# Loads of an image queued between the stores of the image they replace, in the convolution behind a windowed attention

## The chip, the cores and the metric

The kernel runs on one core of a Trainium2 chip. The metric is device time in microseconds (us) of one execution, as the median of several. The engines are TensorE (PE; PEld is its weight load), VectorE (DVE), ScalarE (ACT), GpSimd (POOL) and SyncE (SP). In this kernel SP does no arithmetic: it issues the DMA transfers, in the order of its program, and the 16 DMA engines of the core move the data.

## What is computed

Two layers on x of shape 32 x 112 x 112 x 96 in float32 (images, rows, columns, channels):

```python
# layer 0: shifted window attention (7x7 windows, shift 3, 3 heads)
x = x + attention(groupnorm(x), qkv_w, qkv_b, proj_w, proj_b, bias_table)
# layer 1: depthwise 5x5 convolution as a gate
g = groupnorm(x)
conv = lax.conv_general_dilated(g, kernel5x5, (1, 1), 'SAME', feature_group_count=96)
x = x + (conv * alpha + bias) * g + g
```

The group norm has 32 groups of 3 channels and is taken over an image.

## The kernel before

The program has two phases. The attention phase goes through the images window column by window column, and leaves its result, image by image, in a DRAM tensor `y_patch`, with the rows of scale and shift of the second group norm in `rows_dram`. The change leaves this phase alone. The convolution phase then reads `y_patch` back, one image at a time, and writes `out`.

**Layout of an image in the convolution.** An image lies in one SBUF tile `y_img[u]` of 128 partitions; there are two of them, u = n % 2 for image n. The partitions form `PR` = 4 row groups of `PC` = 32. Row group r (partitions 32r to 32r + 31) holds the image rows that are r modulo 4 (shifted by the halo of 2), and a partition of it holds one column of a patch 32 columns wide, of which 28 are output columns; `NWB` = 4 such patches lie side by side along the free dimension, and `NB` = 28 rows of each residue. So:

- `load(n, u, r)` at L1201 is one DMA: 32 partitions, 44,544 bytes contiguous in each.
- `load_rows(n, u)` at L1196 is one DMA of 128 partitions with 1,152 bytes each, the scale and shift rows.
- `store(n, u, r)` at L1210 is four DMAs, one for each patch: 28 partitions, and in each 28 separate pieces of 96 floats (384 bytes). Each adds 16 to the semaphore `out_stored[r]` when it has landed.

**Compute of an image.** For 24 groups g of four channels, ACT normalises into `z` (L1258, four instructions a group, 96 an image), PE convolves with banded matrices (L1281), DVE adds 1 and multiplies by z (L1311), and POOL (for 16 groups) or DVE (for 8) adds the product into `y_img[u]` in place (L1290). ACT begins an image when the four loads and the rows of it have landed (`y_in[u]`).

**What sets the order of the transfers.** SP runs one program. For image n it waits until DVE and POOL have finished all adds (`added_dve`, `added_pool`, in `finish`), issues the 16 store DMAs, then the rows and the four loads of image n + 2 into the same buffer. Each load waits for `out_stored[r]`, since it overwrites what the store of row group r reads. There is no other wait between them:

```python
def finish(n, u):
    sp.wait_ge(added_dve, 1 + len(DVE_ADDS) * (n + 1))
    sp.wait_ge(added_pool, 2 + len(POOL_ADDS) * (n + 1))
    for r in range(PR):
        store(n, u, r)
```

The last two images have stores and no loads behind them. All transfers of this phase go through one queue, SP's, which feeds the same DMA engines in order of issue.

Of the kernel before, what the change touches and what calls it, by code (L numbers as in the profile page):

```python
# [19 lines left out]
NI, H, W, C = 32, 112, 112, 96  # L20
# [21 lines left out]
PR, PC = 4, 32  # L42
OC = PC - KS + 1
NB, NWB = H // PR, W // OC
# [28 lines left out]
def attention_then_conv(nc, x, qkv_w, qkv_b, proj_w, proj_b, bias_win, taps, alpha, bias, masks, eye, group, out):  # L73
# [7 lines left out]
    with ctx:  # L81
# [3 lines left out]
        def sem(name):  # L85
            return ctx.enter_context(nc.semaphore(name))
# [19 lines left out]
        def sems(name, count):  # L106
# [21 lines left out]
        z_ready, conv_done, gated, added_dve, added_pool, out_stored = (  # L128
            sem("z_ready"), sem("conv_done"), sem("gated"), sem("added_dve"), sem("added_pool"),
            [sem(f"out_stored{r}") for r in range(PR)])  # L130

        phase_b = ExitStack()
        with phase_b:  # L133
# [65 lines left out]
            def y_count(n, j, u):  # L199
                if u == 0:  # L200
                    return 16 * ROW_PIECES * (NW // 2 * n + (j >> 1) + 1)

                return 16 * ROW_PIECES * ((NW // 2 + NW // 4) * n + ((j + 1) >> 1) + ((j + 1) >> 2))
# [959 lines left out]
        with phase_c:  # L1163
# [21 lines left out]
            @block.sync  # L1185
            def _(sp):

                for i in range(4):
                    if i >= 2:
                        sp.wait_ge(band_copied[i % 2], i // 2)  # L1190
                    sp.dma_start(y_img[i % 2][:, 0:MC * C],
                                 band_dram[i // 2, :, MC * (i % 2):MC * (i % 2) + MC, :].rearrange("p m c -> p (m c)")
                                 ).then_inc(band_in[i % 2], 16)

                def load_rows(n, u):
                    sp.dma_start(rows[u][:, :, :].rearrange("p s c -> p (s c)"),  # L1196
                                 rows_dram[bass.ds(n + 1, 1), :, :].rearrange("a p c -> (a p) c")).then_inc(y_in[u], 16)

                def load(n, u, r):

                    sp.dma_start(y_img[u][PC * r:PC * r + PC, :],  # L1201
                                 y_patch[bass.ds(n + 1, 1), r, :, :, :, :].rearrange("a w b v c -> (a w) (b v c)")
                                 ).then_inc(y_in[u], 16)

                def store(n, u, r):
                    img = y_img[u][:, :].rearrange("p (b w c) -> p b w c", w=NWB, c=C)
                    row = (r + PR - HALO) % PR
                    b0 = 0 if r >= HALO else 1
                    for wb in range(NWB):
                        sp.dma_start(out[bass.ds(n, 1), row::PR, OC * wb:OC * wb + OC, :].rearrange("a b w c -> w (a b) c"),  # L1210
                                     img[PC * r + HALO:PC * r + HALO + OC, b0:b0 + NB, wb, :]).then_inc(out_stored[r], 16)


                sp.wait_ge(y_stored[0], y_count(NI - 1, NW - 2, 0))
                sp.wait_ge(y_stored[1], y_count(NI - 1, NW - 1, 1))
                sp.wait_ge(rows_stored, 16 * BORDER * (NI + 1))
                for u in range(2):
                    sp.wait_ge(band_copied[u], 2)
                    load_rows(u, u)
                    for r in range(PR):  # L1220
                        load(u, u, r)

                def finish(n, u):
                    sp.wait_ge(added_dve, 1 + len(DVE_ADDS) * (n + 1))
                    sp.wait_ge(added_pool, 2 + len(POOL_ADDS) * (n + 1))
                    for r in range(PR):
                        store(n, u, r)

                with sp.Fori(0, NI // 2 - 1) as k:
                    for u in range(2):  # L1230
                        n = 2 * k + u
                        finish(n, u)
                        load_rows(n + 2, u)
                        for r in range(PR):
                            sp.wait_ge(out_stored[r], 16 * NWB * (n + 1))
                            load(n + 2, u, r)
                for u in range(2):
                    finish(NI - 2 + u, u)
                for r in range(PR):
                    sp.wait_ge(out_stored[r], 16 * NWB * NI)  # L1240

# [142 lines left out]
```

## Time and profile before

| | us |
|---|---|
| median of 3 runs | 8734.3 |
| lowest, highest | 8708.98, 8743.65 |
| the profiled execution, its own time | 8720.33 |
| its span in the trace | 8718.5 |
| of it the convolution phase, from its first issued load (6767) to the end | about 1952 |
| of that from the first store (6855.6) to the stores of image 30 (8640.7) | 1785.1 |

The time outside the span is 1.8 us. The page gives the busy share of each engine, once over the whole span and once in 40 slices of 218 us. The convolution is what the last nine slices or so show: there the digits of PE and DVE fall, and the digit of the DMA rises from 2 to 8. In answers about a stretch, the DMA share is the mean over the 16 engines and GB/s is what they moved. The records of one DMA engine may overlap, and a packet counts where it starts, so that a short stretch can show a share above 1. "SPq" rows are SP's DMA issues: start, time until the last one of the group was issued, count. An issue takes SP longer when the queue ahead of it has no room.

### The profile page before, as it was taken

What the parts mean: (1) busy time and instruction counts of PE and PEld (TensorE: products, weight loads), DVE (VectorE), ACT (ScalarE), POOL (GpSimd) and SP (SyncE); (2) the same over time, 40 slices, a digit from 0 to 9 for tenths busy, and PEclk for the clock granted to TensorE, in tenths of its full rate; (3) what the DMA queues carried; (4) which work ended last, traced back from release to release, by engine and by line L of the source; (5) the groups of instructions that cost most, each with busy time, mean ns of one, the idle gap of its engine ahead of it and who ended that gap; (6) DMA issues with size and microseconds to landing.
All of it is one profiled execution on the core that took longest, in us unless ns stands there. A gap on an engine that the chain in (4) does not pass through costs nothing. (4 is left out here: it accounts for less than half of the span.)

```text
span 8718.5 us, 343377 instructions
## 1 busy us (share of the span) xinstructions
PE 7835.1 (90%) x115691; PEld 6526.6 (75%) x115691; DVE 6170.4 (71%) x11808; ACT 5828.4 (67%) x10835; POOL 5255.3 (60%) x4155
## 2 busy tenths in 40 slices
PE   7999999999999999999999999999997677777776
PEld 5877777777777777777777777777786566676665
DVE  6888887887888888788778787788886344444443
ACT  5666666666666666666666666666665777787776
POOL 4666666666666666666666666666665444555444
PEclk9999999999999999999999999999998888988888
DMA  4322222222222222222222222223233788888887
GB/s 124 82 77 77 77 78 74 76 77 76 76 77 78 77 77 77 74 78 76 76 74 77 75 78 75 76 74 78 77 78 96 164 186 178 182 179 183 183 187 152
DMA packets 1097641, 879.52 MB, mean 101 GB/s; under 512 B 958885, under 2 KB 981976, under 8 KB 1091844
## 3 DMA queue, kind: packets, MB, share of 16 engines
q1 hardware_dynamic: 1092868, 850.63, 40.6%
q8 instruction: 668, 10.94, 0.5%
q0 software_dynamic: 3584, 13.69, 0.4%
q14 instruction: 521, 4.27, 0.2%
HBM read 509.56 MB, written 355.49 MB: 99 GB/s over the span
## 5 line engine op out<-in xcount | busy, mean ns | idle before, releaser
L548 ACT ACTIVATE k_sb<-psum,b_keys 32x392 f32<-32x392 f32 x2048 | 1144.3, 581 | 1176.9 <-PE psum L936 1125.7
L1281 PE MATMUL psum<-z,band 128*64 128x112 f32 x24576 | 1409.9, 272 | 562.6 <-ACT z L1258 433.3
L1281 PEld LDWEIGHTS psum<-z,band 128*64 128x64 f32 x24576 | 1274.8, 144 | 697.6 <-ACT z L1258 561.0
L1258 ACT ACTIVATE z<-y_img,rows 128x116 f32<-128x116 f32 x3072 | 1483.1, 581 | 432.5 <-DMA y_img<-y_patch 328.0
L488 POOL TENSOR_TENSOR y_dev<-y_strip,pivot_row 112x672 f32<-112x672 f32 x480 | 772.8, 1610 | 1449.9 <-DVE y_strip L785 1449.9
L1290 POOL TENSOR_TENSOR y_img<-gated_z,y_img 128x464 f32<-128x464 f32 x512 | 954.4, 1888 | 1006.2 <-DVE gated_z L1311 1006.1
L456 POOL TENSOR_TENSOR t_sb<-t_sb,mx 113x441 f32<-113x441 f32 (+1 forms) x1536 | 1256.5, 844 | 344.9 <-DVE mx L754 344.8
L936 PE MATMUL psum<-k_sb,q_sb 96*49 96x147 f32 x16384 | 1360.6, 298 | 2.7 <-issue 2.0
L1311 DVE SCALAR_TENSOR_TENSOR gated_z<-psum,small,z 128x464 f32<-128x464 f32 x768 | 538.4, 701 | 1126.2 <-PE psum L1281 1124.9
L936 PEld LDWEIGHTS psum<-k_sb,q_sb 96*49 96x49 f32 x16384 | 992.7, 127 | 305.6 <-issue 294.6
L746 DVE TENSOR_TENSOR t_sb<-psum,bias_sb 113x441 f32<-113x441 f32 (+1 forms) x1536 | 855.8, 557 | 231.8 <-PE psum L936 230.1
L973 PE MATMUL psum<-ident,p_sb 113*113 113x113 f32 x6144 | 911.5, 287 | 94.1 <-issue 73.8
L572 ACT ACTIVATE pt<-psum 113x588 f32<-113x588 f32 x1024 | 671.8, 656 | 446.5 <-PE psum L973 412.1
L987 PE MATMUL psum<-v_sb,pt 113*49 113x66 f32 x24576 | 932.3, 226 | 0.2 <-ACT pt L572 0.2
L973 PEld LDWEIGHTS psum<-ident,p_sb 113*113 113x113 f32 x6144 | 723.2, 186 | 275.5 <-issue 199.1
L987 PEld LDWEIGHTS psum<-v_sb,pt 113*49 113x49 f32 x24576 | 839.4, 127 | 59.2 <-issue 6.5
L754 DVE TENSOR_REDUCE mx<-t_sb 113x9 f32<-113x441 f32 (+1 forms) x1536 | 810.1, 555 | 93.6 <-issue 73.7
L556 ACT ACTIVATE oT<-psum 96x392 f32<-96x392 f32 x1024 | 537.8, 525 | 402.0 <-PE psum L999 389.4
L950 PE MATMUL psum<-w_qkv,xn 96*49 96x96 f32 x16384 | 803.7, 252 | 0.0
L908 PE MATMUL psum<-xn,w_qkv 96*128 96x392 f32 x2048 | 802.0, 514 | 0.0
L540 ACT ACTIVATE xn<-xT,stat 96x392 f32 (+1 forms) x1024 | 681.9, 713 | 171.1 <-issue 124.2
L493 POOL TENSOR_TENSOR y_acc<-y_acc,y_dev 112x672 f32<-112x672 f32 x480 | 773.8, 1612 | 0.0
(94 smaller groups left out, 12577.8 us busy)
## 6 DMA issues: line engine op xcount, KB each, us to landing
y_img<-y_patch SPq DMA_DIRECT2D x128, 1392.0 KB, 22.4
out<-y_img SPq DMA_DIRECT2D x512, 294.0 KB
xres<-in_x SPq DMA_DIRECT2D x485, 252.0 KB
xin<-in_x SPq DMA_DIRECT2D x470, 252.0 KB
y_patch<-y_strip SPq DMA_DIRECT2D x1152, 70.9 KB
y_patch<-y_strip SPq DMA_DIRECT2D x384, 73.5 KB
y_patch<-y_strip SPq DMA_DIRECT2D x288, 60.8 KB
xres<-in_x SPq DMA_DIRECT2D x485, 34.1 KB
```

The source lines that it names most:

```text
L456: nc.gpsimd.tensor_tensor(t_sb[0:PAIRP, p0:p1], t_sb[0:PAIRP, p0:p1], mx[0:PAIRP, p0:p1].unsqueeze(3).broadcast_to([PAIRP, p1 - p0, NH, TOK]),
L548: nc.scalar.activation(dst, src, ACT.Identity, bias=shift).then_inc(k_evac[h][i], 1)
L746: nc.vector.tensor_tensor(t_sb[0:PAIRP, p0:p1].rearrange("q p h k -> q (p h k)"), bk(B_SCORES[i])[0:PAIRP, 0:NH * TOK * (p1 - p0)], bias_s ...
L754: nc.vector.tensor_reduce(mx[0:PAIRP, p0:p1], t_sb[0:PAIRP, p0:p1], AX_X, ALU.max).then_inc(max_done[i], 1)
L908: nc.tensor.matmul(bk(B_Q[i])[0:QK0, 0:HS], w_qkv[:, 0:QK0], xn[:, NP * i:NP * i + NP, 0:TOK], start=True, stop=True).then_inc(q_done[i], 1)
L936: mm = nc.tensor.matmul(bk(B_SCORES[i])[PAD * a:PAD * a + TOK, at:at + NH * TOK], q_sb[:, TOK * w:TOK * w + TOK], k_sb[:, w, :, :].rearran ...
L950: mm = nc.tensor.matmul(bk(B_V + g // 2)[PAD * o:PAD * o + TOK, at:at + C], xn[:, 4 * g + 2 * o + a, 0:TOK], w_qkv[:, 2 * C:3 * C], start= ...
L973: mm = nc.tensor.transpose(bk(b)[0:PAIRP, at:at + PAIRP], p_sb[0:PAIRP, h, pair:pair + 2, :].rearrange("q o k -> q (o k)")[:, 0:PAIRP], id ...
L987: mm = nc.tensor.matmul(av[PAD * a:PAD * a + TOK, 2 * g:2 * g + 2, h, :], pt[m][0:PAIRP, g, h, a, :], v_sb[u][0:PAIRP, NG // 2 * m + g, a, ...
L1258: zz = nc.scalar.activation(z[g % 3][:, i, :], img[:, c, :], ACT.Identity, bias=rows[u][:, 2, c:c + 1], scale=rows[u][:, 1, c:c + 1])
L1281: mm = nc.tensor.matmul(conv_bank(g)[rows_, BLK * i + b0:BLK * i + b0 + OUTB], band[:, block, CG * g + i, rows_], z[g % 3][:, i, NWB * blo ...
L1290: engine.tensor_tensor(part, v[g % 3][:, :, :], part, ALU.add).then_inc(done, 1)
```

## The change

The four stores and four loads of an image exchange are put in another order on SP. Instead of all four `store`, then rows and four `load`, the order is store 0, store 1, rows, load 0, store 2, load 1, store 3, load 2, load 3. Each load keeps its wait for `out_stored` of its row group; the rows of scale and shift now stand behind the wait for `out_stored[0]`. Nothing is added or taken away, on SP or on another engine, and the last two images store as before.

```diff
-                    for r in range(PR):
-                        store(n, u, r)
+
+                def exchange(n, u, ahead):
+
+                    finish(n, u)
+                    for r in range(PR + 1):
+                        if r < PR:
+                            store(n, u, r)
+                        if ahead and r > 0:
+                            sp.wait_ge(out_stored[r - 1], 16 * NWB * (n + 1))
+                            if r == 1:
+                                load_rows(n + 2, u)
+                            load(n + 2, u, r - 1)
 
                 with sp.Fori(0, NI // 2 - 1) as k:
                     for u in range(2):
-                        n = 2 * k + u
-                        finish(n, u)
-                        load_rows(n + 2, u)
-                        for r in range(PR):
-                            sp.wait_ge(out_stored[r], 16 * NWB * (n + 1))
-                            load(n + 2, u, r)
+                        exchange(2 * k + u, u, True)
                 for u in range(2):
-                    finish(NI - 2 + u, u)
+                    exchange(NI - 2 + u, u, False)
```

What stands on SP's queue in the loop, for the image in buffer 0. Before, the last store DMA of row group 1, eight of row groups 2 and 3, and then rows and loads (ISA and REGISTER_ALU rows are waits and address arithmetic):

```order
1125 L1210 DMA out<-y_img 28x28x96
1126 L1210 REGISTER_ALU
1127 L1210 DMA out<-y_img 28x28x96
...
1141 L1210 DMA out<-y_img 28x28x96
1142 L1196 ISA
1143 L1196 DMA rows<-rows_dram 128x288
1144 L1235 REGISTER_ALU
1145 L1201 ISA [waits out_stored0]
1146 L1201 DMA y_img<-y_patch 32x11136
1147 L1201 ISA [waits out_stored1]
1148 L1201 DMA y_img<-y_patch 32x11136
```

The same place after the change, from the last store DMA of row group 1 on:

```order
1125 L1210 DMA out<-y_img 28x28x96
1126 L1234 REGISTER_ALU
1127 L1196 ISA [waits out_stored0]
1128 L1196 DMA rows<-rows_dram 128x288
1129 L1201 ISA
1130 L1201 DMA y_img<-y_patch 32x11136
1131 L1210 REGISTER_ALU
1132 L1210 DMA out<-y_img 28x28x96
...
1139 L1201 ISA [waits out_stored1]
1140 L1201 DMA y_img<-y_patch 32x11136
```

The rows and load 0 moved ahead of the four store DMAs of row group 2, and load 1 ahead of those of row group 3. The end of the exchange, which is the same in both but for the store DMAs that now stand right ahead of load 2:

```order
1147 L1210 ISA
1148 L1210 DMA out<-y_img 28x28x96
1149 L1201 ISA [waits out_stored2]
1150 L1201 DMA y_img<-y_patch 32x11136
1151 L1201 ISA [waits out_stored3]
1152 L1201 DMA y_img<-y_patch 32x11136
```

Loads 2 and 3 still stand behind all stores, each with its own wait.

## Rows read from the trace of the kernel before

**Rows 1.** The page: DMA share and rate of the span in 40 slices.
```profile
DMA  4322222222222222222222222223233788888887
GB/s 124 82 77 77 77 78 74 76 77 76 76 77 78 77 77 77 74 78 76 76 74 77 75 78 75 76 74 78 77 78 96 164 186 178 182 179 183 183 187 152
```

**Rows 2.** Busy time in one stretch; columns as its head line says.
```profile
core 0: us, PE busy (x) PEld busy (x) DVE busy (x) ACT busy (x) POOL busy (x), PEclk, DMA share, GB/s
6855.00:8640.00 1785.00, 1321.86 (x23036) 1195.13 (x23036) 738.00 (x960) 1389.50 (x2880) 894.59 (x481) 0.89 0.85 181
```

**Rows 3.** Waits of the engines, then of SP's queue, 6855 to 8640.
```profile
ACT z L1258 <- DMA y_img<-y_patch: 297.6, 27, 20.5
ACT z L1258 <- DVE gated_z L1311: 97.6, 70, 5.2
SPq L1225 <- DVE y_img L1290: 585.6, 29, 33.0
SPq L1201 <- DMA out<-y_img: 11.5, 25, 0.9
```

**Rows 4.** Order of time on SP: start, us taken to issue, what, count.
```profile
6855.64 26.20 SPq L1210 DMA_DIRECT2D out<-y_img  x16
...
6974.85 26.44 SPq L1210 DMA_DIRECT2D out<-y_img  x16
...
7568.75 26.08 SPq L1210 DMA_DIRECT2D out<-y_img  x16
7595.02 1.87 SPq L1196 DMA_DIRECT2D rows<-rows_dram  x1
7597.14 3.47 SPq L1201 DMA_DIRECT2D y_img<-y_patch  x4
7619.15 31.40 SPq L1210 DMA_DIRECT2D out<-y_img  x16
...
8520.98 26.18 SPq L1210 DMA_DIRECT2D out<-y_img  x16
...
8640.72 72.60 SPq L1210 DMA_DIRECT2D out<-y_img  x32
```

**Rows 5.** Order of time on ACT, those that followed a wait for a load.
```profile
7036.26 5.81 ACT L1258 ACTIVATE z<-y_img,rows 128x116 f32<-128x116 f32 x12 [19.01 <-DMA y_img<-y_patch]
...
7629.64 5.79 ACT L1258 ACTIVATE z<-y_img,rows 128x116 f32<-128x116 f32 x12 [18.93 <-DMA y_img<-y_patch]
7684.67 46.20 ACT L1258 ACTIVATE z<-y_img,rows 128x116 f32<-128x116 f32 x96 [1.24 <-DMA y_img<-y_patch]
...
8582.06 5.81 ACT L1258 ACTIVATE z<-y_img,rows 128x116 f32<-128x116 f32 x12 [20.45 <-DMA y_img<-y_patch]
```

**Rows 6.** Stretches within an exchange that met an idle queue, columns as in rows 2.
```profile
7449.00:7451.00 2.00, 1.45 (x16) 1.45 (x18) 0.00 (x0) 2.00 (x6) 0.00 (x0) 0.50 0.77 181
7451.00:7453.00 2.00, 2.00 (x32) 2.00 (x30) 0.20 (x1) 2.00 (x5) 0.00 (x0) 0.66 0.85 171
...
7459.00:7477.00 18.00, 16.37 (x302) 14.22 (x298) 9.60 (x13) 18.00 (x38) 11.20 (x6) 1.00 0.78 168
...
7480.00:7508.00 28.00, 14.48 (x264) 12.84 (x260) 9.18 (x12) 14.04 (x30) 12.40 (x7) 0.86 0.92 190
```

**Rows 7.** Stretches of stores that had queued behind loads, columns as in rows 2.
```profile
7390.00:7392.00 2.00, 0.00 (x0) 0.00 (x0) 0.00 (x0) 0.12 (x1) 0.00 (x0) 0.50 0.98 227
7392.00:7394.00 2.00, 0.07 (x2) 0.07 (x4) 0.00 (x0) 2.00 (x5) 0.00 (x0) 0.50 1.09 248
7394.00:7396.00 2.00, 2.00 (x22) 2.00 (x24) 0.00 (x0) 2.00 (x5) 0.00 (x0) 0.50 0.99 226
7396.00:7398.00 2.00, 2.00 (x28) 2.00 (x26) 0.68 (x1) 1.68 (x4) 0.00 (x0) 0.56 0.89 186
7398.00:7400.00 2.00, 2.00 (x47) 2.00 (x44) 0.82 (x3) 1.94 (x4) 0.01 (x1) 1.00 0.79 172
...
7416.00:7418.00 2.00, 1.83 (x38) 1.61 (x36) 1.78 (x3) 2.00 (x5) 1.76 (x1) 1.00 2.08 473
7418.00:7420.00 2.00, 1.83 (x40) 1.62 (x36) 0.77 (x2) 2.00 (x5) 1.95 (x2) 1.00 0.11 22
```

**Rows 8.** DMA issues, 6855 to 8640: count, KB each, median us to landing.
```profile
y_img<-y_patch SPq DMA_DIRECT2D x120, 1392.0 KB, 20.2
out<-y_img SPq DMA_DIRECT2D x480, 294.0 KB
```

## The prediction

> **What bounds the kernel now.** I read the page's slices first: the attention phase moves 74 to 82 GB/s for most of its length, and only the last nine slices, the convolution, keep the DMA engines at seven or eight tenths [rows 1]. The change touches nothing else. The stretch from the first store to the stores of image 30 is 1785.1 us for 30 images, or 59.5 each [rows 4]. In it no engine is full: ACT, the busiest, works 1389.5 of 1785 us, and the DMA share is 0.85 [rows 2]. So neither is a plain bound, and I look at who ends ACT's waits: the landing of a load, 297.6 us in 27 waits; DVE ends 97.6 us [rows 3].
>
> The order of time shows two kinds of exchange, in turn. The stores of an even image, as at 7568.75, meet an idle queue; SP issues the sixteen in 26.1 us, the rows and the loads behind them, and ACT starts the new image at 7629.64, after 18.9 us of idleness [rows 4, 5]. The stores of the odd image were issued at 7619.15, while those loads were still moving, and took 31.4 us to issue; their loads landed for ACT at 7684.67, when it had waited 1.2 us only [rows 4, 5]. So the bound is the loop of buffer 0: exchange (stores out, next image in), compute, exchange. For image 2 the exchange took 6974.85 to 7036.26, 61.4 us; for image 28, 8520.98 to 8582.06, 61.1 us; over the 14 exchanges from the one to the other the mean is 60.5 [rows 4, 5]. The period from the first to the last of these loops is (8640.72 - 6855.64) / 15 = 119.0 us, which leaves 58.5 for the compute of an even image with its last adds. Buffer 1's exchange fits beside that compute, nearly to the microsecond: from landing to landing it takes 7684.67 - 7629.64 = 55.0 us.
>
> **The change, part by part.** It moves DMAs and waits on SP alone; instruction counts are the same, and so are the bytes: 16 x 294 KB = 4.82 MB out and 4 x 1392 KB = 5.70 MB in, with 0.15 MB of rows [rows 8]. What can change is how long the exchange of an even image takes; every us of it is worth 15 us of the kernel's time.
>
> *Stores are slow because they are supplied slowly.* Behind an idle queue they move 181, 171, then steadily 168 GB/s, so 4.82 MB take 28.7 us [rows 6]. This is also SP's pace: 26.1 us for 16 issues is 1.63 each. Where the stores had been issued behind loads, they start at 227, 248, 226 and 186 GB/s for 2 us each, and fall back to 172 [rows 7], the stores of an odd image that reached the engines at about 7390. So the DMA engines can take these 384-byte pieces at about 234 GB/s, the mean of the first three, and what limits them at 168 is the supply from SP's side; a queue that was filled during a load lets them catch up. The excess is (59 + 80 + 58 + 18) x 2 us = 430 KB, about one and a half store DMAs, which at 168 GB/s are 2.6 us saved each time stores come behind a load. The edge before 7390 is not in these rows and its ramp costs something, so I take 2.4.
>
> *How often that happens.* Before, at most once an exchange, at its start, and in the even ones never. After, the stores of row group 2 stand behind load 0, and those of row group 3 behind load 1. A load is 1.43 MB at 190 GB/s [rows 6], 7.5 us, long enough for 430 KB to be supplied. So the even exchange saves 2 x 2.4 = 4.8 us and takes 55.7. Bounds: nothing below; and above, twice the 3.6 us a group of four DMAs (7.2 us at 168 GB/s) would save if the queue held most of it, some 8 us.
>
> *The waits.* Each load still waits for its row group's stores, and on SP a wait now also holds up stores. The one for `out_stored[0]`, ahead of rows and load 0, comes first to be late: queued behind it are rows, load 0, eight stores and the other loads. In the trace of before SP came to the wait of row group 3 about 5.3 us after the last store was issued (rows 1.87, loads 3.47) and all these waits together are 11.5 us in 25, so a store group has landed some 5.8 us after its last issue [rows 3, 4]. After the change SP has the four stores of row group 1 to issue in between, 4 x 1.63 = 6.5 us. The wait costs nothing, with 0.7 us to spare; beyond that SP is still 3 to 5 us ahead of the data, which covers it again. The waits of row groups 1 and 2 come after a whole load, and that of 3 has load 2, 7.5 us, as its cover. The two moved issues, rows and load 0, take SP 1.87 + 0.9 us; they were on the same path before. Cost: 0, up to 1 us an exchange.
>
> *What is late next.* Buffer 1's exchange also gets two more catches, so it becomes some 50 us long and stays hidden behind the even image's compute; ACT's short waits of 1 to 2 us before odd images go, which is off the loop. Compute does not touch the DMAs. The even images still follow an idle stretch of ACT of 15 us or so, with TensorE granted 0.50, its 1.2 GHz level, at their start as now [rows 6, 7], so their 58.5 us stay. The loop: 58.5 + 55.7 = 114.2 us in place of 119.0; below it lie two exchanges on the DMA engines, about 101, and ACT's own work, 2 x 46.3 = 92.6. Over 15 loops this is 72 us. The first two images' loads, the last 32 stores (72.6 us) and the attention phase stay as they are.
>
> Sum: 8720.3 - 72 = 8648 for the profiled execution; it ran 14 us below the median, so for the median 8734.3 - 72 = 8662.
>
> **Where a rule would say otherwise.** In the stretches of stores the DMA share is 0.78, and of loads 0.92 [rows 6]. By the Trainium skill ("DMA: Bandwidth & Descriptors", on why a DMA increments its semaphore by 16) a DMA is spread over the largest number of engines up to 16 that divides its slowest dimension, so 28 partitions use 14. A share of 0.78 would then be 12.5 busy of 14, 11% of the time of the two caught groups (14.4 us) could be won, 1.6 us a loop or 24 us in all, and the median would be 8710; the rows by themselves give 8662. No row shows single engines, and the share of 1.09 in a stretch of the same stores speaks against that ceiling [rows 7].
>
> **The rivals.**
> A. *The DMA engines are nearly the limit themselves*, the fast start is an effect of the first stores after a pause only, and the order of the queue moves nothing. For it: 0.85 mean share in the phase [rows 2]. Against: stores that met an idle queue show no such start, 181 GB/s and no more [rows 6], which puts the speed down to the queue ahead. If 0.92, the share in loads, is as full as the engines get, stores at 0.78 can be 15% shorter, in the two groups that stand behind a load (14.4 us) 2.2 us a loop: at 15 loops 0 to 33 us, 8701 to 8734, in the middle 8717.
> B. *More is won.* With loads and stores in turn, engines that run ahead or behind mix the two kinds, and loads also go faster beside stores; or SP fills the queue deeper during a load. For it: landing to landing, an exchange that had queued up takes 55.0 us against 60.5, 5.5 less and not 2.4; some of it is only the latency of the first and the last transfer, which an idle queue shows and a full one hides. If two catches bring 8 to 9 us a loop, 15 x 8.5 = 128 us: 8606.
> C. *Slower: each change between stores and loads costs time on the DMA engines.* An exchange has one change from stores to loads now and three afterwards, and two back that an even one never had. Against it: at the change the stretches show 473 and 22 GB/s, together 248 a us over 4 us, no dip [rows 7]. It decides where the four more changes cost over 1.2 us each, for 4.8 in all; at 2 us each the loop is 3.2 us longer than now: 15 x 3.2 = 48 us, 8782.
> That the change would not do what it says is ruled out by the order on SP's queue.
>
> **How the numbers follow.** Chances: the forecast 0.61, with its own range of 1.5 to 3.6 us a catch, 8626 to 8689; A 0.20; B 0.12; C 0.07. The predicted time is the forecast's, 8662. For 8 in 10 the range must take in most of A and the near half of B, and the runs' own spread of 35 us: 8605 to 8730. About 0.5%, 44 us, is what a measurement of this kernel can tell from no change: 8690. The forecast lies almost wholly beyond it, with B that is 0.68 for faster; A with the forecast's slow edge gives 0.26 for the same; C gives 0.06 for slower.
>
> **What would show it right or wrong.** In the profile of the changed kernel the even exchange, from the first store's issue to ACT's start, should be 55 to 57 us where it is 60.5; the loop 114 us; ACT's waits for loads some 230 us rather than 297.6. Within an exchange the rate should rise above 220 GB/s twice, right after load 0 and load 1. SP's waits for `out_stored` should stay below 1 us; one of several us in front of the rows would show the wait binding. If the stores behind load 0 run at 168 GB/s from their first us, A is right. If the exchange is shorter and the time isn't, the compute of even images has grown, which I hold at 58.5.

## The result, and the profile after

The changed kernel takes 8598.4 us (median of 4 runs, 8593.5 to 8643.0); beside it the kernel before has 8721.6 us (4 runs). The ratio is 0.9877, with a 95% interval of 0.9843 to 0.991: 1.2% faster, 107 us on the 8734.3 us that the prediction started from (the two medians alone are 123 us apart). The forecast was 72 us. The profiled execution took 8593.5 us (span 8591.7), 127 us less than the profiled one of before.

The page's slices of the kernel after. The attention phase is as it was; in the convolution the DMA share and the rate are a step higher than in [rows 1], 193 to 201 GB/s where 178 to 187 stood:

```profile
PEclk9999999999999999999999999999999799999998
DMA  4322222222222222222222222222232599998897
GB/s 128 81 77 76 77 76 76 74 74 77 75 76 74 77 77 74 75 78 76 78 78 75 78 76 78 76 78 78 75 80 65 141 200 201 197 196 194 193 196 165
```

The stretch from the first store to the stores of image 30, which answers to [rows 2]. It is 1642.7 us long (6859.6 to 8502.3), or 54.8 an image where it was 59.5. TensorE's granted clock averages 0.92 of the 2.4 GHz level, where it was 0.89:

```profile
6860.00:8502.00 1642.00, 1300.89 (x22988) 1177.98 (x22982) 736.81 (x959) 1386.17 (x2870) 897.64 (x480) 0.92 0.91 197
```

The waits in that stretch, of the engines and then of SP, against [rows 3] (us in all, times, longest):

```profile
ACT z L1263 <- DMA y_img<-y_patch: 184.5, 28, 13.7
PEld psum L1286 <- issue: 81.4, 54, 4.3
PE psum L1286 <- issue: 73.2, 49, 4.2
ACT z L1263 <- DVE gated_z L1316: 66.8, 66, 3.5
...
SPq L1225 <- DVE y_img L1295: 249.1, 29, 15.7
SPq L1210 <- POOL y_img L1295: 95.0, 29, 7.5
SPq L1201 <- DMA out<-y_img: 83.2, 30, 3.2
```

ACT waits 184.5 us for loads instead of 297.6 (some 230 were forecast), and SP waits only 249 us for the end of an image instead of 586. Two rows need a second look later: SP's waits for `out_stored` grew from 11.5 to 83.2 us, and there is a wait of TensorE that I had passed over in the profile of before. It is "issue": nothing that the profile shows held the engine up. This is the row of before that I did not use, over its 30 images:

```profile
PE psum L1281 <- issue: 120.1, 47, 5.3
```

Two exchanges on SP after the change, in order of time, to be read against [rows 4]:

```profile
7510.18 12.23 SPq L1210 DMA_DIRECT2D out<-y_img  x8
7522.68 1.03 SPq L1196 DMA_DIRECT2D rows<-rows_dram  x1
7523.89 1.37 SPq L1201 DMA_DIRECT2D y_img<-y_patch  x1
7525.44 10.31 SPq L1210 DMA_DIRECT2D out<-y_img  x4
7535.93 1.79 SPq L1201 DMA_DIRECT2D y_img<-y_patch  x1
7537.90 9.57 SPq L1210 DMA_DIRECT2D out<-y_img  x4
7547.65 4.86 SPq L1201 DMA_DIRECT2D y_img<-y_patch  x2
7570.30 11.89 SPq L1210 DMA_DIRECT2D out<-y_img  x8
```

ACT starts the next images at these times, which answers to [rows 5]:

```profile
7514.69 5.80 ACT L1263 ACTIVATE z<-y_img,rows 128x116 f32<-128x116 f32 x12 [9.10 <-DMA y_img<-y_patch]
...
7566.19 5.83 ACT L1263 ACTIVATE z<-y_img,rows 128x116 f32<-128x116 f32 x12 [0.64 <-DMA y_img<-y_patch]
...
7626.09 5.81 ACT L1263 ACTIVATE z<-y_img,rows 128x116 f32<-128x116 f32 x12 [10.88 <-DMA y_img<-y_patch]
```

The exchange from 7510.18 ended at 7566.19 (56.0 us), the one from 7570.30 at 7626.09 (55.8 us). The two kinds of exchange have changed places. The stores of the even image, at 7510.18, are issued 4.5 us before ACT starts on the odd image's loads at 7514.69; those of the odd image, at 7570.30, come 4.1 us after the even image's loads, and it is they that meet an idle queue. Over all, by the same two marks (first store issued, ACT's start; and from there to the next store issued), as means over images 2 to 29:

| | exchange, even / odd | compute, even / odd | an image |
|---|---|---|---|
| before | 60.4 / 65.8 | 58.5 / 53.2 | 59.5 |
| after | 56.0 / 56.1 | 53.5 / 54.5 | 54.8 |

(The odd 65.8 of before includes the time in which the stores stood behind the even image's loads, some 10 us; after the change it is the even 56.0 that includes some 5 us of this.) So of the exchanges that meet an idle queue, 60.4 us (even, before) became 56.1 (odd, after). Both buffers are now nearly alike, and 56.0 + 53.5 is the loop of the even one, 109.5 us for two images where the forecast was 114.2.

Within an exchange, the stores after load 0 (first four us, then the second half of them alone) and after load 1, and the last two loads, columns as in [rows 2]:

```profile
7532.00:7536.00 4.00, 1.59 (x25) 1.25 (x23) 1.66 (x2) 4.00 (x9) 2.20 (x1) 0.88 0.86 194
7534.00:7536.00 2.00, 0.43 (x5) 0.43 (x6) 0.55 (x1) 2.00 (x5) 1.86 (x1) 0.76 1.09 248
7546.00:7550.00 4.00, 3.68 (x74) 3.25 (x71) 2.38 (x3) 4.00 (x10) 2.34 (x2) 1.00 1.09 248
7550.00:7564.00 14.00, 11.43 (x216) 10.35 (x214) 6.20 (x9) 12.94 (x27) 7.75 (x6) 1.00 1.00 210
```

Stores that come behind a load run at 248 GB/s at first, twice in the exchange, as forecast; the stretch of 194 GB/s includes the change itself. And loads 2 and 3 follow each other at 210 GB/s with no gap, although SP waited some 2.8 us between issuing them.

So half of what the loop gained is as worked out, 4.5 us from the exchange. The other 5 us came from the compute of even images, which I had held at 58.5 us. The experiments are mostly about that. Over 15 loops both together are 142 us. The profiled execution gained 127, since the loops began 4 us later and the last 32 stores, which I had said would stay as they are, took 84.2 us to issue in place of 72.6 [rows 4]:

```profile
8502.33 84.21 SPq L1210 DMA_DIRECT2D out<-y_img  x32
```

### The profile page after: what moved, and what is told of

The parts are those of the page before. It is cut to its first block and busy times, and to the rows that moved or that the text cites. A ratio compares the mean times of both kernels' runs of the same rounds, so it can differ in the third digit from the quotient of the medians.

```text
span 8591.7 us, 343377 instructions
## 1 busy us (share of the span) xinstructions
PE 7827.1 (91%) x115691; PEld 6522.7 (76%) x115691; DVE 6169.5 (72%) x11808; ACT 5832.9 (68%) x10835; POOL 5262.5 (61%) x4155
## 5 line engine op out<-in xcount | busy, mean ns | idle before, releaser
L1286 PE MATMUL psum<-z,band 128*64 128x112 f32 x24576 | 1392.5, 270 | 449.4 <-ACT z L1263 367.6
L987 PEld LDWEIGHTS psum<-v_sb,pt 113*49 113x49 f32 x24576 | 841.3, 127 | 59.5 <-issue 6.9
```

Source lines behind the costliest of these rows:

```text
L987: mm = nc.tensor.matmul(av[PAD * a:PAD * a + TOK, 2 * g:2 * g + 2, h, :], pt[m][0:PAIRP, g, h, a, :], v_sb[u][0:PAIRP, NG // 2 * m + g, a, ...
L1286: mm = nc.tensor.matmul(conv_bank(g)[rows_, BLK * i + b0:BLK * i + b0 + OUTB], band[:, block, CG * g + i, rows_], z[g % 3][:, i, NWB * blo ...
```

## The experiments

Times are medians. The kernel before was run beside each version; ratios are to it. Exchange and compute are read as in the table above.

**How much one catch is worth.** Stores 0 to 2 first, so that one group only stands behind a load:

```diff
-                    for r in range(PR + 1):
...
+                    for what, r in (("store", 0), ("store", 1), ("store", 2), ("load", 0), ("store", 3), ("load", 1), ("load", 2), ("load", 3)):
```

> The order of the change with one interleaving less: stores 0, 1 and 2, then rows and load 0, store 3, loads 1 to 3. Only the stores of row group 3 stand behind a load. Theory (each group of stores that queues up behind a load saves about 2.3 us of the exchange, and compute shortens when ACT's pause before an image gets shorter): exchange 60.5 - 2.3 = 58.2 us, between the 60.5 of before and the 56.0 after; compute of an image on average between 55.8 and 53.9 us, so about 8655 us. Rival (nothing but having any load between stores matters, or both interleavings are needed): 8598 or 8721 us.

Measured: 8661.6 us, ratio 0.9928 (0.9901 to 0.9954), 57.0 us an image. The exchange that meets an idle queue is that of the odd images here: 58.8 us, with a compute of 56.5. One catch thus takes 1.7 us off the exchange and two take 4.4, against the 2.4 each of the forecast. Compute, a mean of 55.0 us over both kinds, lies between before and after too.

**Is it the shorter exchange that shortens compute?** The order of before, with three store DMAs of sixteen left out:

```diff
-                    for wb in range(NWB):
+                    for wb in range(kept):
...
+                def kept(r):
+                    return NWB - (r > 0)
```

> The order of before, with 3 of the 16 store DMAs of each image left out (the fourth patch of row groups 1 to 3), except for the last two images; that part of the output is not written. It shortens the exchange by 3 x 1.63 = 4.9 us without touching the order. Theory (the shorter exchange itself shortens ACT's pauses and with them the compute that follows a pause): exchange 55.6 us, and the even images' compute falls from 58.5 to about 54 us as after the change; about 8598 us, as the change. Rival (the compute of even images fell because loads and stores are mixed, not because the exchange is shorter): compute stays 58.5, only 15 x 4.9 = 73 us are won, about 8648 us.

Measured: 8653.2 us, ratio 0.9919 (0.9891 to 0.9946). The theory fell, the rival's number was met. The exchange was 54.6 us for even images, but compute stayed at 58.7 us, and that of odd images even rose to 57.1 from 53.2. ACT's pauses were shorter (9.0 and 2.4 us on average, against 17.5 and 2.6), and it didn't help. What had grown was this row:

```profile
PE psum L1284 <- issue: 166.6, 64, 6.2
```

**Is it the granted clock after a long pause?** Constant matmuls fill TensorE's wait ahead of even images:

```diff
+            KEEP = (145, 0)
...
+                        for _ in range(KEEP[u]):
+                            nc.tensor.matmul(bk(7)[0:64, 0:OUTB], band[:, 0, 0, 0:64], band[:, 1, 0, 0:OUTB], start=True, stop=True)
```

> The order of before, with 145 matmuls of constant data into an unused PSUM bank at the start of each even image on TensorE, where it waits some 20 us for the first z; at 0.12 us each they fill some 17 us of the wait. Nothing is left out. Theory (the 58.5 us of compute in even images against 53.1 in odd ones is the price of the TensorE clock that is granted at 0.50 after a long pause): even compute falls to about 53.5 us with the exchange still at 60.5 us, so about 15 x 5 = 75 us less, 8645 us. Rival (the compute is longer because of DMA traffic beside it, or for the pipeline's start): even compute stays at 58.5 or grows, 8721 us or more.

Measured: 9078.4 us, ratio 1.0417 (1.0384 to 1.0449). As a test of the clock it failed, since the added matmuls took nearly twice my estimate (29.9 us for the 145) and began late. TensorE in order of time at such a place:

```profile
7600.43 3.34 PE L1284 MATMUL psum<-z,band 128*64 128x112 f32 x44 [3.23 <-issue]
7614.04 29.93 PE L1277 MATMUL psum<-band 128*64 128x112 f32 x287 [10.27 <-issue]
```

They wait for no data, yet TensorE stood still for 10.3 us ahead of them, while loads were moving; it did so for 9.3 to 11.3 us at the start of all but the first of this kernel's even images. What was missing can be read from the DMA packets of the trace. Besides the loads and stores, there are packets of 16 KB on a queue of their own, "q8 instruction", some 7 an image. One of the shorter stops in the kernel before, on TensorE, and what the DMA engines moved from 7544 to 7548:

```profile
7547.81 4.41 PE L1281 MATMUL psum<-z,band 128*64 128x112 f32 x53 [3.15 <-issue]
...
q1 hardware_dynamic: 18, 0.76, 91.7%
q8 instruction: 1, 0.02, 2.1%
```

That one packet of instructions ended at 7546.24, and TensorE went on 1.6 us later. This is the rule: before, each of the 45 stops over 0.5 us in the 30 images ended 1.3 to 1.7 us after such a packet had ended, and each of these packets had begun with 15 or more load packets under way. With the change it is 1.2 to 1.8 us for all 44, in the kernel with stores left out the same for all 63. The stops also stand at fixed places of the program: before, in most of the 16 even images there is one ahead of the record of matmul 532 and one ahead of 656, of 768 in an image. So the stops are TensorE waiting for its own instructions. The load packets of 44,544 bytes take 3.5 us each (median). The Trainium skill ("Runtime: NRT & Kernel Launch", instruction fetch mechanics) has each engine fetch its program in blocks of 16 KiB by a DMA queue of its own, and calls the cost mostly hidden; in this kernel it isn't.

**One load of 128 partitions.** In place of four of 32, behind all stores, in the order of before:

```diff
-                    sp.dma_start(y_img[u][PC * r:PC * r + PC, :],
-                                 y_patch[bass.ds(n + 1, 1), r, :, :, :, :]...
+                    sp.dma_start(y_img[u][:, :],
+                                 y_patch[bass.ds(n + 1, 1), :, :, :, :, :]...
```

> The order of before, but with one load DMA of all 128 partitions in place of four of 32, issued once all stores of the image have landed. Loads of 32 partitions move at 190 to 204 GB/s. Theory P (what limits them is how few partitions, and so SBUF ports, one DMA reaches at a time): 5.7 MB land in some 16 to 20 us in place of 29, the exchange takes 60.5 - 11 + 2 for the wait that is now exposed = about 51 us, and the median is 8480 to 8540 us, below the change. Theory E (each of the 16 DMA engines moves only 13 GB/s, or the source in DRAM is the limit): exchange 60.5 + 2 us, 8721 to 8750 us.

Measured: 8445.4 us, ratio 0.9675 (0.9639 to 0.971), the first version that beats both kernels clearly. A stretch within the load of a whole image, columns as in [rows 2]:

```profile
7544.00:7556.00 12.00, 10.96 (x200) 9.67 (x202) 6.64 (x9) 12.00 (x27) 7.93 (x5) 1.00 0.96 411
```

TensorE's wait for instructions over its 30 images:

```profile
PE psum L1280 <- issue: 0.2, 1, 0.2
```

The load moves 411 GB/s where the loads of 32 partitions move 190 [rows 6], so neither the source in DRAM nor the DMA engines limited those. The trace agrees with what the Trainium skill states ("SBUF — State Buffer", on the DMA port swizzle): partitions 0 to 31 reach 8 of the 16 ports. No run tried 64 partitions, so that it is the ports, and not the number of partitions, is not shown. The exchange is 50.2 to 51.2 us, compute 51.7 (even) and 50.8 (odd), an image 51.0. And TensorE's waits for instructions are gone, although 59 of its 225 instruction packets began with more than 8 load packets under way; these took 1.65 us each (median). The even images still follow a pause of 8.9 us, with the clock granted at 0.50 for their first matmuls, the odd ones follow none:

```profile
7516.00:7520.00 4.00, 1.65 (x18) 1.65 (x20) 0.00 (x0) 3.69 (x8) 0.00 (x0) 0.50 0.80 176
```

The 0.9 us between 51.7 and 50.8 is all that such a pause costs here. The pause in the kernel before was longer, 17.5 us; the longest without stops is some 13 us, in the kernel without lead below, and compute there is 51.6.

**Shorter packets, in the order of before.** Each load is cut into four along the free dimension:

```diff
+            CUTS = ((0, 8), (8, 15), (15, 22), (22, 29))
...
+                    for lo, hi in CUTS:
+                        sp.dma_start(y_img[u][PC * r:PC * r + PC, lo * NWB * C:hi * NWB * C],
+                                     y_patch[bass.ds(n + 1, 1), r, :, lo:hi, :, :]...
```

> The order of before, with every load cut along the free dimension into four DMAs of about 11 KB a partition, so that a DMA packet is a quarter as long (0.9 us in place of 3.5). New theory: TensorE waits up to 5 us for its own instructions (120 us in 47 waits before, 0.2 us in the kernel with one 128-partition load), since they are fetched through the same DMA engines and stand behind load packets of 3.5 us; each such stop lets the granted clock fall and lengthens compute. Expected: those waits fall to under 50 us, even compute from 58.5 to about 55 us, exchange 60.5 us as before or 1 us more for 12 more issues, about 8675 us. Rival (these waits hang on how many bytes are moving and not on the size of a packet, or cost nothing): waits near 120 us, about 8721 us.

Measured: 8662.6 us, ratio 0.9945 (0.9928 to 0.9962). Waits for instructions fell to 69.0 us in 45, not to the forecast 50 or less; compute of even images fell to 52.2 us (odd 55.1), and the exchange that meets an idle queue, now the odd one, took 60.9 us. So packets a quarter as long took away some 40% of the waiting and no more: the length of a packet is not the whole of it.

**Shorter packets, in the order of the change:**

> The order of the change, with every load cut into four DMAs of about 11 KB a partition. By the theory of instruction fetches TensorE's waits for instructions, 81 us with the change, fall to under 40 us, compute from 54 to 52 us, exchange 56 us: about 8560 us. If the change had already taken away what these waits cost, or more issues in the middle of the exchange hold up the stores: 8598 to 8640 us.

Measured: 8556.0 us, ratio 0.9824 (0.9799 to 0.985). The waits for instructions, here from 6860 to 8485, are down to

```profile
PE psum L1288 <- issue: 4.0, 8, 0.7
```

and compute is 51.4 us for even and 51.5 for odd images, beside an exchange of 56.8 and 56.9. The bytes and the order are those of the change; only packets are shorter.

**Without the group of lead:**

```diff
-                    for r in range(PR + 1):
...
+                    for what, r in (("store", 0), ("load", 0), ("store", 1), ("load", 1), ("store", 2), ("load", 2), ("store", 3), ("load", 3)):
```

> The order of the change without its lead: store 0, load 0, store 1, load 1, store 2, load 2, store 3, load 3 (rows ahead of load 0). Three groups of stores stand behind a load, but every load waits for the group issued right ahead of it. Theory: each of the four waits now runs until the group has landed, and leaves the DMA engines without work for about 3 us (1.2 us of landing and 1.8 us until the next transfer moves), 12 us in all, against 3 x 2.3 = 7 us that the queueing saves: exchange 60.5 + 5 = 65 us where it is 56.0 with the change, compute near 54 us, about 8721 to 8780 us. Rival (one group of lead is not needed, since SP waits while the load ahead moves): exchange 54 us, 8560 us or less.

Measured: 8740.6 us, ratio 1.0015 (0.9993 to 1.0038): no gain at all. SP's waits for stores, on both lines:

```profile
SPq L1201 <- DMA out<-y_img: 432.9, 87, 5.6
SPq L1196 <- DMA out<-y_img: 121.0, 29, 5.9
```

These are 19 us an image, and the exchange is 67.4 us, 11.3 more than with the change. It includes some 7 to 9 us in which the first stores stand behind the other image's last load: the transfers of the two images now follow each other without a pause, 59.5 us an image, and they set the pace by themselves. So the lead of one group is what makes the interleaving pay. And this kernel shows the other half of the story: its loads stand one by one between stores, TensorE waits 1.3 us for instructions in all, and compute is 51.6 and 51.5 us.

**Halves of 128 partitions.** Stores and loads in two halves along the free dimension, load of the first half ahead of the last eight of 32 store DMAs:

```diff
+                    for r in range(PR):
+                        store(n, u, r, 0)
+                    for r in range(PR):
+                        store(n, u, r, 1)
+                        if ahead and r == 1:
...
+                            load(n + 2, u, 0)
+                    if ahead:
...
+                        load(n + 2, u, 1)
```

> Loads of 128 partitions as in the kernel with one load (exchange 50.4 us), but in two halves along the free dimension, and stores in two halves to match: stores of the first half, of the second half's row groups 0 and 1, rows, load of the first half, stores of the second half's groups 2 and 3, load of the second half. One group of stores stands behind a load. Theory: exchange 50.4 - 2.3 = about 48 us, compute 51 us, so 49.5 us an image, and 30 x 1.5 = 45 us less than the kernel with one load: about 8400 us. Rival (32 store DMAs of half the size cost SP and the supply more than the catch brings back): 8445 us or more.

Measured: 8435.1 us, ratio 0.9696 (0.9667 to 0.9725). The interval overlaps that of the kernel with one load. Its exchange is 50.3 to 51.1 us, as long as there: no catch shows, and the forecast of 8400 us fell. Which of its parts eats the catch was not looked into.

**What limits the stores.** The order of before, with stores 2 and 3 issued by ScalarE on its queue:

```diff
-                    for r in range(PR):
+                    for r in range(PR // 2):
                         store(n, u, r)
...
+                        for r in range(PR // 2, PR):
+                            stores[0](n, u, r, act)
```

> The order of before, but the stores of row groups 2 and 3 are issued by ScalarE on its own queue once the image is finished, beside those of groups 0 and 1 on SyncE. It costs ScalarE time, so the whole is slower; what is looked at is the rate during stores. Theory of supply (168 GB/s is what one issuing queue supplies in pieces of 384 bytes): with two queues the stores run at 220 to 250 GB/s from their first us. Rival A of the prediction (the DMA engines limit them): 168 to 180 GB/s with either.

One execution, 9249.6 us, slower as it had to be. The stores of an image, from both queues at once:

```profile
7556.00:7570.00 14.00, 0.00 (x0) 0.00 (x0) 0.00 (x0) 0.00 (x0) 0.00 (x0) 0.51 0.98 227
```

227 GB/s over 14 us, for the same pieces of 384 bytes that move at 168 from one queue [rows 6]. So the limit of the stores at 168 GB/s is what one queue supplies, not the DMA engines; rival A is out.

**Compute against TensorE's stops.** Stops are the row "PE ... issue" over the stretch of 30 images, divided by 30; compute is the mean of even and odd images. The versions with added matmuls and with two queues are left out, since TensorE and ACT have other work in them.

| kernel | stops, us an image | compute, us |
|---|---|---|
| one load of 128 | 0.0 | 51.2 |
| halves of 128 | 0.0 | 51.2 |
| without lead | 0.04 | 51.6 |
| shorter packets, order after | 0.15 | 51.5 |
| shorter packets, order before | 2.3 | 53.6 |
| after | 2.4 | 54.0 |
| one catch | 3.1 | 55.0 |
| before | 4.0 | 55.9 |
| stores left out | 5.6 | 57.9 |

All nine lie within 0.4 us of 51.4 + 1.12 x stops, with exchanges from 50 to 67 us and pauses of ACT from none to 17 us. It shows within the kernel before, too: from ACT's start to the first store, an even image has 5.8 us of stops and an odd one 2.3, beside the compute of 58.5 and 53.2; with the change it is 2.5 and 3.4, beside 53.5 and 54.5. Over images 2 to 29 of the kernel before, stops and compute have a correlation of 0.97. That is the term that I had missed.

## Why the prediction was right, and where it was not

*The size.* The direction was right, and so was about half of the gain. The loops gained 142 us where I had worked out 72, and the start and the last stores gave 16 back. That the result still lies in the range of 8605 to 8730, as 107 us off 8734.3, is in part luck: the loop's gain alone would be below it.

*The bound.* Right: the loop of exchange and compute of one buffer set the pace, and shortening the exchange shortened it. The kernel with stores left out shows it best: even exchange 5.9 us shorter, its compute unchanged, the loop 119.0 to 113.2 us. Without the lead, where the transfers have no pause, it holds no longer.

*Two catches of 2.4 us.* Right: the exchange that meets an idle queue went from 60.4 to 56.1 us, with 55.7 forecast; one catch brought 1.7, two 4.4. The reason given, supply from one queue, stood the test with two queues. In part the gain is another: by the packets, four stores begin 1.1 to 1.5 us before the load ahead of them has ended, and the next load 1.2 to 1.5 us before they have. A load and four stores take 12.0 us together where 6.7 and 7.5 stood before, 2.2 less; how much of this is faster supply and how much the overlap was not separated.

*The waits cost nothing.* Right in the sum, and my mark for it was wrong. I had named waits for `out_stored` above 1 us as a sign of trouble; they are 83.2 us in 30, 2.8 each. They stand between loads 2 and 3, where SP arrives early and load 2 covers them: no gap shows in the stretch of 14 us, and the exchange is as long as worked out. The group of lead is what covers the others, as the kernel without it shows: 11.3 us an exchange.

*"So their 58.5 us stay."* This is the step that failed. I took the long compute of even images for the price of a long pause and a clock granted at 0.50 after it. A pause of 8.9 us costs some 0.9 us. The larger part was TensorE waiting for its own instructions while loads moved: 120 us before, 73 after, in a row of the waits that I had left aside because it named no releaser. By the table's slope the 4.0 us an image cost 4.5 us of compute before, and the 2.4 cost 2.7 after. Even images, whose compute lay beside the odd exchange with its four loads back to back, gained 5.0 us; odd images lost 1.3. In the loop this is 5 us in 119, as much as the catches gave.

Why mixing loads with stores cuts the stops is shown in its outline alone: single loads between stores cause next to none (without lead), four long loads in a row the most. Short packets leave 2.3 us an image in the order of before and 0.15 in the order of the change, so that neither the packets nor the order does it alone. How a fetch gets its turn among load packets on a DMA engine, and what part is played by where in the program the loads happen to fall, was not measured.

*The rivals.* B, 128 us, was nearer to the measured 107 than the forecast's 72, for reasons that only in part occurred: the two kinds do mix where they meet, but the exchange did not save more than forecast. Its number is met by a term that it does not have. C and A are out. The rule about 14 engines would have left a gain of 24 us, far from what was measured; but the share of 1.09 that I held against it proves nothing, since the records of one DMA engine may overlap. No row shows how many engines a store uses.

## What to carry to other kernels

Where one queue carries transfers of many small pieces and transfers of few large ones, let a large one stand between groups of small ones: the small ones queue up meanwhile, and run faster afterwards. Keep one group of lead between a store and the load that must wait for it, or the waits take more than the mixing gives. Look for "issue" among the waits of an engine with a long program, and for the instruction packets that end just before it goes on. Loading all 128 partitions in one DMA (ratio 0.9675) was worth more here than the order of the queue (0.9877); cutting the packets of large loads was worth less by itself (0.9945) and added to the order (0.9824).

## What the runs showed of the hardware

- TensorE stood still up to 5.3 us at a time (6.2 with stores left out, some 10 with added matmuls) for want of instructions, while DMAs with 44.5 KB a partition to 32 partitions moved; it went on 1.2 to 1.8 us after the packet of instructions had ended. Over nine kernels, compute rose by 1.1 us for each us of it.
- A load of all 128 partitions moved 411 GB/s, one of 32 partitions some 190 to 210.
- Pieces of 384 bytes move at 168 GB/s from one issuing queue and 227 GB/s from two.
- A pause of 9 us before an image, with TensorE granted 0.50 (1.2 GHz) at its start, cost 0.9 us of 51.
